# A four-layer attention and expert kernel on eight cores: a new order for its first microseconds, and dummy products in TensorE's pauses

### Which function is being tuned?

```python
def attend(q, k, v):                     # 16 heads of width 8
    scores = einsum('bhid,bhjd->bhij', q, k) * 8 ** -0.5
    scores = where(allowed, scores, -inf)
    return einsum('bhij,bhjd->bhid', softmax(scores, -1), v)

# x: (4, 256, 128), ctx: (4, 512, 128)
x = x + L0_xattn(layernorm(x), ctx, mask)            # keys and values from ctx
x = x + L0_ffn(layernorm(x))                         # gelu experts, width 512
x = x + L1_xattn(ctx, layernorm(x))                  # causal in steps of 4 keys
x = x + L1_ffn(layernorm(x))                         # gated experts, width 352
x = x + L2_xattn(layernorm(x), ctx, key_mask, mask)
x = x + L2_ffn(layernorm(x))                         # silu-gated experts, width 256
x = x + L3_xattn(layernorm(x), ctx, ctx)
x = x + L3_ffn(layernorm(x))                         # convolution, self-attention, relu experts, width 512
```

### What does the change do?

VectorE clears 12 of the 16 heads' key operands of buffer 0 (8 before), GpSimd 4, and GpSimd's clearing of buffer 1 is planned behind the first maximum. The blocks of the operands are laid out anew, so that each part of the keys is contiguous, and the keys of a layer are placed by 6 transfers in place of 8; for layer 0, ScalarE's queue issues 3 of them. The weights of layer 1 are loaded with the first loads; the masks of layer 2 and later weights are loaded behind the first exponential, and GpSimd's work on those masks is put behind the first exponential of layer 1. The columns of ones of all values are written at once. The warm-up of TensorE needs a vector of ones from VectorE in place of the identity, and is 8 products of 512 columns (24 of 128 before). After it, dummy products of 512 columns, whose results nobody reads, are put wherever the plan has a pause of TensorE of over 0.8 us. The lengths in the plan, and the priorities LEAD, are set anew, so the order of steps differs in places over the whole kernel.

```diff
-Q_MID, Q_LO, Q_HI = (0, 2), (2, 3), (3, 6)
-K_HI, K_MID, K_LO = (1, 4), (0, 4), (5, 6)
+Q_LO, Q_HI, Q_MID = (0,), (1, 3, 5), (2, 4)
+K_HI, K_MID, K_LO = (0, 3), (3, 5), (5, 6)
...
+DVE_WIDE = 12
+BEGIN = 0.75
+
+PAUSE, SPARE, FILL_US = 0.8, 0.25, 0.216
...
+    def fill(self, order, places, emptied, begun, ended):
+
+        stays = {b: [] for b in range(BANKS)}
+        left = {}
+        for step in self.us:
+            if self.empties[step]:
+                left.setdefault(self.empties[step], []).append(step)
+        for step in order["pe"]:
+            for tenant, _ in self.takes[step]:
+                for b in places[tenant]:
+                    stays[b].append((begun[step], max(ended[x] + self.lag[x] for x in left[tenant]), left[tenant]))
+        pe, last = [], None
+        for step in order["pe"]:
+            if last is None:
+                pe.append(step)
+                last = ended[step] if step[0] == "warm" else None
+                continue
+            pause = begun[step] - last
+            n = int((pause - SPARE) / FILL_US)
+            if pause > PAUSE and n:
+                for b in range(BANKS):
+                    past = [x for x in stays[b] if x[0] < begun[step]]
+                    if all(x[1] <= last for x in past):
+                        name = ("fill", len(pe))
+                        places[name] = [b]
+                        emptied[name] = [x for stay in past[-1:] for x in stay[2] if ENGINE[x[0]] != "pe"]
+                        self.many[name] = n
+                        begun[name], ended[name] = last, last + n * FILL_US
+                        pe.append(name)
+                        break
+            pe.append(step)
+            last = ended[step]
+        order["pe"] = pe
+
+
+def placing(a, m):
+
+    return "k_place_act" if a == 0 and m else "k_place"
...
-    for name, lag in (("ctx", 4.5), ("x", 5.0), ("wq0", 5.0), ("cols", 5.2), ("mask0", 5.0)):
-        add(("load", name), us=0.08, lag=lag, rank=50.0)
-    for name, lag in (("wk0", 4.2), ("wv0", 4.6)):
-        add(("act_load", name), us=0.05, lag=lag, rank=50.0)
-    for name in ("wo0", "wa1", "rows", "wrouter", "wa2", "mask2", "mask2T", "keep", "b2", "wa3", "wa4", "wconv"):
-        add(("load", name), ("k_place", 0, 2), us=0.08, lag=4.0)
+    last = None
+    for name, lag in (("ctx", 4.2), ("x", 3.3), ("wq0", 3.6), ("cols", 3.8), ("mask0", 3.0), ("wa1", 7.0), ("wo0", 6.0)):
+        add(("load", name), us=0.47, lag=lag, behind=[last], rank=50.0)
+        last = ("load", name)
+    last = None
+    for name, lag in (("wk0", 4.0), ("wv0", 4.2)):
+        add(("act_load", name), us=0.45, lag=lag, behind=[last], rank=50.0)
+        last = ("act_load", name)
+    for name in ("rows", "wrouter", "b2", "wa2", "mask2", "mask2T", "keep", "wa3", "wa4", "wconv"):
+        behind = [("k_place", 0, 2, 0)] if name in ("rows", "wrouter", "b2", "wa2") else [("exps", 0, 1, 0)]
+        add(("load", name), us=0.47, lag=8.0, behind=behind)
...
+    def cleared(b):
+        return [("wide_d" if i < DVE_WIDE else "wide", i) for i in range(16 * b, 16 * b + 16)]
+    add(("warm_data",), us=0.25, rank=90.0)
+    add(("warm",), ("warm_data",), us=3.4, takes=[("warm",)], empties=("warm",), rank=60.0)
...
+    for i in range(DVE_WIDE):
+        add(("wide_d", i), us=0.27, rank=20.0)
+    for i in range(DVE_WIDE, 32):
+        add(("wide", i), us=0.27, behind=[("maxima", 0, 0, 0)] if i >= 16 else (), rank=20.0 if i < 16 else 0.0)
...
+    add(("ones", "values"), us=0.85, rank=22.0)
...
+    add(("stairs",), us=1.6, behind=[("exps", 0, 0, 0)])
     for t in range(NT):
-        add(("unseen", t, 0), load("mask2"), us=0.75)
-        add(("unseen", t, 1), load("mask2T"), us=0.75)
+        add(("unseen", t, 0), load("mask2"), us=0.8, behind=[("exps", 1, 0, 0)])
+        add(("unseen", t, 1), load("mask2T"), us=0.8, behind=[("exps", 1, 0, 0)])
...
+        add(("expert", i), ("expert", i - 2) if i >= 2 else None,
+            ("down", old // NE, 1, unit_of(old // NE, old % NE, last_chunk(old // NE))) if old >= 0 else None, us=0.5, lag=5.5,
+            behind=[("k_place", 0, 2, 0)])
...
-            add(("k_store", a, part), (name, a), us=0.08, lag=1.8)
-            add(("k_place", a, part), ("k_store", a, part), us=0.08 * (4 if part == 1 else 2), lag=3.6)
-            if a < 2:
-                steps.after["k_place", a, part] += [("wide_d" if i < 8 else "wide", i) for i in range(16 * a, 16 * a + 16)]
-            else:
-                steps.after["k_place", a, part].append(("scores_t", a - 2, 1, NP - 1))
+            add(("k_store", a, part), (name, a), us=0.42, lag=1.75)
+            for m in range(2):
+                add((placing(a, m), a, part, m), ("k_store", a, part), *(cleared(a) if a < 2 else [("scores_t", a - 2, 1, NP - 1)]),
+                    us=0.85, lag=2.8)
...
+        CLEARED = [("wide", 15), ("wide", 31)]
+
+        def place_keys(eng, a, part, m):
+            eng.wait_ge(*signals.stored(a, part))
+            if a >= 2:
+                eng.wait_ge(*done("scores_t", a - 2, 1, NP - 1))
+            elif part == 0:
+                eng.wait_ge(*done(*CLEARED[a]))
+                if a == 0:
+                    eng.wait_ge(*done("wide_d", DVE_WIDE - 1))
+            x, y = (K_HI, K_MID, K_LO)[part]
+            src = k_parts[a, part, m * HALF:(m + 1) * HALF, :].rearrange("(d p) n -> d p n", p=NP)
+            o = KOPS[HALF * m + DH * x:HALF * m + DH * y, a % 2, m::2, :]
+            eng.dma_start(o, src.unsqueeze(0).to_broadcast([y - x, DH, NP, SK]) if y - x > 1 else src)\
+               .then_inc(signals.handle("k_place", a), 16)
...
-                first, end = (K_HI, K_MID, K_LO)[part]
-                blocks = [(first, end)] if part != 1 else [(0, 1), (4, 5)]
-                for m in range(2):
-                    src = k_parts[a, part, m * HALF:(m + 1) * HALF, :].rearrange("(d p) n -> d p n", p=NP)
-                    for x, y in blocks:
-                        r = HALF * m + DH * x
-                        o = KOPS[r:r + DH * (y - x), a % 2, m::2, :]
-                        sp.dma_start(o, src.unsqueeze(0).to_broadcast([y - x, DH, NP, SK]) if y - x > 1 else src)\
-                          .then_inc(signals.handle("k_place", a), 16)
+            def k_place(a, part, m):
+                place_keys(sp, a, part, m)
...
+            def unread(n, *tenant):
+                for _ in range(n):
+                    pe.matmul(bank(*tenant), WARM[:, 0:P], WARM[:, :], start=True, stop=True)
+
             def warm():
-                pe.wait_ge(*done("identity_b"))
+                pe.wait_ge(*done("warm_data"))
                 room("warm")
-                for _ in range(24):
-                    pe.matmul(bank("warm")[:, 0:P], IDB[:, :], IDB[:, :], start=True, stop=True)
+                unread(8, "warm")
+
+            def fill(i):
+                room("fill", i)
+                unread(steps.many["fill", i], "fill", i)
```

More of the change, by code:

```diff
@@ L136 @@
 ON = {
-    "pe": "warm keys values turn project query_rows scores shift_rows scores_t sums rows cols out forward_turn route up down "
+    "pe": "warm fill keys values turn project query_rows scores shift_rows scores_t sums rows cols out forward_turn route up down "
           "gates_turn gates_bias conv_turn conv own_keys own_key_rows own_values own_back",
-    "act": "act_load loaded kept high placed_a shifted exps summed c_kept forward_kept act gates_kept k_high k_mid v_kept table "
+    "act": "act_load k_place_act loaded kept high placed_a shifted exps summed c_kept forward_kept act gates_kept k_high k_mid v_kept table "
            "padded convolved own_k_high own_k_copied_a own_v_kept",
-    "dve": "wide_d root_scale stats scale rest mid low placed_v maxima recip divide added scaled inputs gates h weigh second k_rest k_masked "
+    "dve": "warm_data wide_d root_scale stats scale rest mid low placed_v maxima recip divide added scaled inputs gates h weigh second k_rest k_masked "
            "k_low mask_row specials spread own_part own own_k_rest own_k_mid own_k_low own_k_copied_v own_rows left left_own affine done",
@@ L151 @@
 LEAD = {
[L152 to L157, removed]
+        "c_kept": 9.4, "divide": 43.0, ("down", 0, 1): -1.6, ("down", 1, 0): -3.8, ("down", 1, 1): -35.0, ("down", 3, 0): -9.1,
+        "exps": -33.5, "forward_turn": 5.0, ("maxima", 2, 1): 8.0, "maxima": -24.9, "out": 12.8, ("project", 4, 0): -34.5,
+        "project": 12.1, ("query_rows", 1, 0): -1.8, "scale": -12.5, "scaled": 26.4, ("scores", 0, 0): 2.8,
+        ("scores", 2, 1): -1.7, ("scores", 3, 0): -5.2, ("scores_t", 0, 0): 3.6, ("scores_t", 1, 0): 6.4, "shift_rows": 12.3,
+        ("sums", 0, 0): 5.9, ("sums", 3, 1): -5.1, ("up", 0, 0): -13.2, ("up", 1, 0): -4.8, ("up", 2, 0): -10.9,
 }
@@ L165, in __init__ @@
     def __init__(self):
-        self.after, self.behind, self.us, self.lag, self.takes, self.empties, self.rank = {}, {}, {}, {}, {}, {}, {}
```

(124 more changed lines are left out.)

17 lines of the change are left out of this document (9 added, 8 removed).

### What does the profiler show before the change?

The page is one execution under the profiler, slowest core; times in us unless marked ns, Lnnn a source line. Parts: engine busy times, 40 slices in busy tenths (PEclk is TensorE's granted clock), DMA queues, the critical chain, the costliest instruction groups (busy, mean ns, idle before and its releaser), DMA issues.

```text
span 316.3 us, 8162 instructions; the slowest of 8 cores (308.4 to 316.3 us)
## 1 busy us (share of the span) xinstructions
PE 267.3 (84%) x3116; PEld 220.2 (70%) x3116; DVE 197.2 (62%) x612; ACT 162.6 (51%) x323; POOL 60.5 (19%) x140
## 2 busy tenths in 40 slices
PE   2464596999999999999999999999789994783994
PEld 1341264689999866899998667899657774562993
DVE  4853494848655889445699684577888623652123
ACT  1230064997666756843235757633347871552462
POOL 6910165012210101301301101414000001010200
PEclk9755597999999999999999999999969997877599
DMA  3138762649417720031036200000750000000000
GB/s 81 53 91 215 175 209 60 162 96 287 116 35 230 242 56 2 2 71 33 0 120 231 87 0 3 2 3 2 236 162 3 2 4 0 0 3 0 2 0 8
DMA packets 13127, 24.42 MB, mean 77 GB/s; under 512 B 2033, under 2 KB 8226, under 8 KB 13090
## 3 DMA queue, kind: packets, MB, share of 16 engines
q1 hardware_dynamic: 12802, 23.78, 26.7%
q10 hardware_dynamic: 288, 0.13, 0.2%
HBM read 22.10 MB, written 1.64 MB: 75 GB/s over the span
## 4 chain that ended last, share of the span: by engine, by line
PE 66%; issue 8%; DVE 8%; DMA 7%; ACT 4%; POOL 3%; SPq 3%; POOLq 0%; DVEq 0%; ACTq 0%
PE PS L1501 16%; PE PS L1512 10%; PE PS L1449 10%; PE PS L1429 9%; PE PS L1403 7%; DMA M2T<-in_mask2T 4%; PE PS L1376 3%; DVE NM L1117 2%; PE PS L1425 2%; ACT PT L943 2%; DVE XN L1084 2%; SPq L703 2%; DMA CTX<-in_ctxT 2%; DMA k_parts<-KPARTS 1%; PE PS L1458 1%
## 5 line engine op out<-in xcount | busy, mean ns | idle before, releaser
L943 ACT ACTIVATE PT<-PS 128x1024 f32<-128x1024 f32 (+2 forms) x72 | 65.5, 944 | 16.2 <-PE PS L1429 12.2
L1117 DVE TENSOR_REDUCE NM<-PS 128x1 f32<-128x512 f32 (+1 forms) x96 | 55.9, 637 | 17.5 <-PE PS L1403 17.1
L1403 PE MATMUL PS<-KOPS,QOP 113*128 113x512 bf16 (+1 forms) x144 | 47.9, 404 | 7.5 <-DMA KOPS<-k_parts 6.5
L1501 PE MATMUL PS<-XNT,W 128*128 128x128 f32 (+1 forms) x384 | 52.2, 285 | 0.5 <-ACT XNT L896 0.5
L1512 PE MATMUL PS<-W,H 128*128 128x128 f32 (+1 forms) x352 | 50.8, 280 | 0.2 <-DVE H L1221 0.2
L1501 PEld LDWEIGHTS PS<-XNT,W 128*128 128x128 f32 (+1 forms) x384 | 48.1, 195 | 1.2 <-issue 1.1
L1512 PEld LDWEIGHTS PS<-W,H 128*128 128x128 f32 (+1 forms) x352 | 45.7, 193 | 1.5 <-DVE H L1221 0.4
L1429 PEld LDWEIGHTS PS<-QOP,KOPS 117*128 117x128 bf16 x544 | 36.0, 103 | 13.5 <-issue 2.7
L1429 PE MATMUL PS<-QOP,KOPS 117*128 117x128 bf16 (+3 forms) x544 | 42.8, 226 | 1.0 <-ACT PT L943 0.9
L1449 PE MATMUL PS<-PT,V 128*32 128x128 f32 (+3 forms) x1088 | 35.5, 271 | 1.2 <-ACT PT L943 1.2
L967 ACT ACTIVATE H<-PS,C 128x128 f32<-128x128 f32 x96 | 28.6, 370 | 15.2 <-PE PS L1501 8.0
(11 more groups left out here) (185 smaller groups left out, 337.1 us busy)
## 6 DMA issues: line engine op xcount, KB each, us to landing
W<-in_we SPq DMA_DIRECT2D x16, 512.0 KB, 5.3
W<-in_we SPq DMA_DIRECT2D x8, 544.0 KB, 4.4
W<-in_we SPq DMA_DIRECT2D x8, 384.0 KB, 3.6
k_parts<-KPARTS SPq DMA_DIRECT2D x12, 128.0 KB, 5.6
KOPS<-k_parts SPq DMA_DIRECT2D x8, 192.0 KB
KOPS<-k_parts SPq DMA_DIRECT2D x24, 64.0 KB
WA<-in_wattn SPq DMA_DIRECT2D x4, 256.0 KB, 10.9
R<-in_rows SPq DMA_DIRECT2D x1, 648.0 KB, 8.7
```

Source lines behind the costliest of these rows:

```text
L943: act.activation(o, x, ACT.Exp, scale=SCALE).then_inc(*ends("exps"))
L1117: dve.tensor_reduce(m, x, AX.X, ALU.max).then_inc(*ends("maxima"))
L1403: pe.matmul(bank("scores", a, t, h)[:, 0:n], QOP[0:MASKED, h // 2, tile(t)], KOPS[0:MASKED, a % 2, h, 0:n], start=True, stop=True).then_in ...
L1501: ins = pe.matmul(o[0:z, tile(2 * i + j)], W[:, wslot(l, e), w:w + z], x, start=True, stop=True)
```

### What were the times without the change?

| what | before |
|---|---|
| time, median of 3 runs | 317.89 us (315.33 to 319.16) |
| time of the profiled execution | 318.12 us |
| its span, slowest core (of 308.4 to 316.3) | 316.3 us |
| TensorE products busy | 267.3 us (84%) |
| VectorE busy | 197.2 us (62%) |
| ScalarE busy | 162.6 us (51%) |
| GpSimd busy | 60.5 us (19%) |
| one maximum on VectorE (96 of them), mean | 637 ns |
| one exponential on ScalarE (72 of them), mean | 944 ns |
| granted TensorE clock, mean of the slowest core | 0.908 |

### What was predicted before the run?

The prediction took waits to bound the start, with TensorE all but full from 80 us on. It summed 317.9 - 14 - 3 + 3 = 304 us, with a little from the clock 303 us, range 294 to 310.

### Faster or slower?

New time over old: 1.0102, so slower.

The changed kernel takes 320.79 us (median of 20 runs, 317.75 to 324.92), the one before 317.94 us beside it. The ratio is 1.0102, with a 95% interval of 1.0069 to 1.0136: slower by 1%, where 303 us was forecast. The profiled execution has spans of 313.5 to 318.7 us; the slowest core is core 7, as before.

A forecast was written before the change was run, and what follows sets the result against it.

The forecast's parts named there:

- its largest term: First 60 us: the 12 maxima that took from 24 to 40 us end near 26 us, 14 us earlier.
- the first scores at 18 or 19 us: Start of the kernel: first scores 9 to 10 us earlier than the 28.30 us before.
- without expert weights in their way: Layer 0's key placing: two queues place keys clear of expert weights, helping first scores start 9 to 10 us earlier.
- the first twelve maxima done by 26 us: After the first scores: VectorE's maxima, at 0.637 us, set the pace and end 14 us earlier.
- XN: Start, VectorE: two layer-norm scalings, held 4.30 us beside GpSimd's clearing of buffer 1, become free, about 4 us.
- an earlier start for an earlier end: From 80 us TensorE is all but full, so the gain is how much earlier that state begins.
- Three microseconds were set aside for crowded transfers: Loss term: transfers of layer 1's keys and of experts crowd together, costing about 3 us.
- The wait for the transposed mask: GpSimd, standing until 43.36 us with the maxima's shifts behind: removing this wait adds perhaps 3 us of gain.
- the stop for layer 1's weights: TensorE, nine scores after the first, stops until 36.23 us; the change takes this away, no separate size given.
- The dummy products: TensorE: they raise the clock from 0.50, mattering little while VectorE sets the pace; later cost or give 1 us.
- The strongest way to the other side: Full part: new order and dummy products delay real products more than the start gives, 321 us; slower 0.03.

### Why was the prediction wrong?

**The main cause.** The kernel became slower because the keys of layer 0 were placed later, not earlier: the first scores start at 37.90 us in place of 28.30. The forecast was 303 us, and its largest term was a gain of 14 us. It had the first scores at 18 or 19 us, by two queues "without expert weights in their way", and the first twelve maxima done by 26 us. This step failed: in the slowest core the twelfth maximum ends at 45.8 us, where it was 41.4 before. In the profile 20.86 us pass from the issue of the last placing to its landing. Three things that make this up were each undone in a run; all three together were not, so their shares need not add up.

- *The second queue is overtaken.* The forecast had no experts' weights in the way of the placings. With ScalarE's three placings moved back to SyncE's queue, and nothing else, the first scores start 6 to 7 us earlier and the time falls from 320.79 to 317.44 us. With both queues kept and the experts' weights held back, they start 8 to 10 us earlier. SyncE issues the weights at 17.58 us, right behind its own placings, while ScalarE's transfers share the engines with them; behind all six placings in one queue the weights come at 23.41 us. ScalarE's 0.39 MB took 17.6 us in the changed kernel and 10 us with the weights held back. In both, its queue moved its first packet at 19 us or later, some 4 us after the first issue, for a reason that no run shows. The Trainium skill, page "DMA: Bandwidth & Descriptors", section "Queues, rings and completion order", says that each DMA engine takes turns, packet by packet, between the queues that have work for it; the runs agree, and none here shows the turns themselves.
- *The merged transfers use few DMA engines.* With the weights held back, the rate was 72 GB/s at a DMA share of 0.2 while three-block transfers ran, and then 49 GB/s at 0.1, by their order the two-block ones. With the middle part of all layers' keys placed block by block as before, the first scores came 3 us earlier and the changed kernel took 317.0 us, 3.8 us less. Before the change, only the high part had this form, and it was issued at 10.84 us, long before it was needed. Now all placings stand behind all stores, from 14.32 us on. The same page of the Trainium skill, section "Rules for kernel authors", says that an outermost dimension of c entries under 16, for example a leading broadcast, keeps a whole transfer to at most c engines; both shares here agree with it.
- *XN was not freed.* The forecast had XN, VectorE's two scalings of the layer norm, free of GpSimd's clearing of buffer 1, since the plan has this behind the first maximum. But that is a place in the plan, not a wait in the program: GpSimd reached the 16 clears at 8.77 us and ran them for 4.11 us, and XN took 3.99 us, where it was 4.30 before. With one queue and a real wait for the first maximum the two scalings took 0.82 us, the first scores started 2.7 us earlier than with one queue alone, and the time was 2.25 us lower. The Trainium skill, page "SBUF — State Buffer", section "SBUF: two separate sides", says that of a GpSimd instruction and a VectorE instruction in a two-port mode the one that starts first has a common pair of ports for its whole instruction, and the other waits. The run agrees that one waits for the other, but here VectorE waited through all 16 clears and not one of 0.31 us; that XN was in such a mode is not shown.

**The gain turned into a new wait.** The forecast took an earlier start for an earlier end, since TensorE is full from 80 us on. This step failed too. The full part did carry the difference on (in the slowest core 6.75 us behind at 83 us, 6.03 us at 267 us), but it begins only when the keys of layer 3 are made. The change also put layer 3's weights and the key mask behind ten experts' weights, and their consumer, the keys of layer 3, comes at 67 to 80 us. In the three runs with first scores by 33.3 us and these loads left there TensorE stops before them: 4.33 us with one queue, 4.81 us with the late clearing besides, 8.78 us with the weights held back, where first scores at 30.10 us gave no gain at all (320.43 us). With those two loads moved forward the time fell from 315.19 to 308.87 us. With that, the placings on one queue and the late clearing, the rest of the change beats the kernel before by 2.8% (0.9717, 0.965 to 0.9784), and still with first scores no earlier than before (28.6 to 30.7 us, against 25.4 to 29.2).

**Three microseconds were set aside for crowded transfers** of layer 1's keys and of the experts. This was the right mechanism with the wrong size and place: it was named for later layers, and at the first scores the crowding cost most. Holding the weights back brought them 8 to 10 us earlier.

**What was right.** The wait for the transposed mask, 13.57 us with the shifts of the maxima behind it, is gone, and so is the stop for layer 1's weights. The first exponential comes 8.3 us after the first score (46.16 - 37.90), where it was 14.8 us before (43.09 - 28.30). That is 6.5 us that hide a part of the later start: the first attention tile ends no later than before (64.32 us, 64.88 before).

**The dummy products** were put at a cost or gain of 1 us. They give about 3.4 us: without them the kernel took 324.16 us, and the granted clock of 260 to 280 us was 0.71, against 1.00 with them. They lie in pauses between short dependent products at the end, where the clock was lower before (0.80).

**The strongest way to the other side** was named as a bad order in the full part. Its time, 321 us, came out by luck, as its reason did not: from 80 to 120 us TensorE is as full as before (39.21 of 40 us, 39.33 before).

**What stays open.** In six of the eight cores of the changed kernel TensorE also stops for 1.2 to 2.9 us within the sums near 70 us, which the profile puts down to nothing, and in the slowest core the granted clock of 72 to 80 us is 0.57 (1.00 before). That is likely a part of the loss. In the slowest core the profile shows instructions being loaded in that stop, 16 KB at 70.7 us; that the stop is this loading is not shown. Such stops stand in four cores each with the middle part placed block by block (0.8 to 2.0 us) and without dummy products (1.1 to 1.6 us), and in none with one queue alone. The high part placed block by block was not tried, nor one transfer with the eight rows outermost. With one queue and late clearing the placings still run from 11.2 to some 29 us; what their shape costs there was not measured.

### What carries over to other kernels?

Look at the DMA share while a transfer that everything waits for is alone: here 0.2 and 0.1 went with shapes of three and two blocks, near three and two engines of sixteen, and merging transfers by a leading broadcast cost more than the saved issues. A critical transfer on a second queue is not ahead of bulk that the first queue issues behind it; put the bulk after its landing or all on one queue. When work is moved in a list made by a plan, check in the trace that something really holds it there, and for every load moved back, which consumer comes first once the start is earlier.

### What was not expected of the hardware?

The last placings hold the same 49 GB/s for over 4 us (0.18 MB from 24.5 to 28.5 us, most of it from one queue) while the DMA engines are 0.1 busy. ScalarE's queue moves its first packet some 4 us after the first issue, with or without bulk beside it (issued at 14.89 us, moving from 19.5 us on). Dummy products of 512 columns in pauses of a chain of short products keep the granted clock at 1.00 from 260 to 280 us (0.71 without them), and this pays although they come between real ones. With the two scalings XN, 0.82 us of work, VectorE stands for 3.99 us beside GpSimd's 16 clears, which is as long as the clears last (4.11 us).
